# Mixture-of-experts layer: token rows scattered into expert regions, lists loaded plainly, expert outputs added in memory

### Which function is being tuned?

```python
def _L0_ffn_ref(hidden_states, ...):
    router_logits = x @ gate_w.T
    routing_probs = softmax(router_logits)
    topk_w, topk_idx = jax.lax.top_k(routing_probs, K)          # K = 4 of E = 16
    topk_w = topk_w / topk_w.sum(axis=-1, keepdims=True)
    combine = (one_hot(topk_idx, E) * topk_w[..., None]).sum(1)
    shared = _silu_mul(x @ shared_gate_up.T, SI) @ shared_down.T   # SI = 704
    shared = shared * sigmoid(x @ shared_gate_vec.T)
    def step(acc, ew):
        h = _silu_mul(x @ w_gu.T, I)                               # I = 176
        return (acc + h @ w_d.T * cw[:, None], None)
    sparse, _ = scan(step, zeros, (expert_gate_up, expert_down, combine.T))
    return shared + sparse
x = x + _L0_attn_ref(_layernorm(x), ...)
x = x + _L0_ffn_ref(_layernorm(x), ...)
```

### Which lines change?

A token's whole row (256 values of `xn2`, its 16 expert weights, its number: 273 words) is scattered in the dense part into a region per expert, 128 rows per indirect DMA, 16 of them per shared turn as before. The weights of the experts are therefore worked out in the same turn, ahead of the scatter, and ScalarE stages the rows. A list is then 128 consecutive rows, which the sync engine loads with a plain DMA at a row number read into a register. ScalarE multiplies the output by the weight when it leaves PSUM, and GpSimd scatters it with an addition in memory into one of four sums; the first holds the running result, the other three are filled with zeros at the start. The last part loads the four sums and adds them. The region of each expert is closed with 128 padding rows. `xn2` is no longer stored plainly, the table and its load are gone, and ten experts' weights instead of eight fit in buffers that are free early.

```diff
+XW = ID0 + 1
+REGION = TOKENS + P
-EARLY, EARLIER = SD0 // EW, RT0 // EW
+EARLY = (FRONT_W + 5 * KD * CHUNK) // EW
...
             for n, (a, b) in enumerate(PIECES):
-                sp.dma_start(wraw[:, a:b], w1[:, a:b]).then_inc(piece_in[n], 16)
+                sp.dma_start(wraw_c(a, b - a), w1[:, a:b]).then_inc(piece_in[n], 16)
+
+            sp.wait_ge(consts, 1)
+            for other in sums[1:]:
+                sp.dma_start(other[:, :].rearrange("(t p) d -> p t d", p=P),
+                             zeros[:, 0:D].unsqueeze(1).to_broadcast([P, TOKENS // P + 1, D])).then_inc(b_zero, 16)
+            sp.dma_start(sums[0][TOKENS:TOKENS + P, :], zeros[:, 0:D]).then_inc(b_zero, 16)
...
                     sp.wait_ge(*pair_done.before(turn, "W1"))
-                    expert_weights(range(EARLIER))
-                    sp.wait_ge(*pair_full.at(turn, SHARED_UP[-1]))
-                    expert_weights(range(EARLIER, EARLY))
+                    expert_weights(range(EARLY))
+                    sp.wait_ge(fills_set, 1)
+                    for e in range(E):
+                        to = sp.value_load(fill_row[0:1, e:e + 1], min_val=0, max_val=E * REGION - P)
+                        sp.dma_start(xs[bass.ds(to, P), :], zeros[:, :]).then_inc(pads_out, 16)
 
                     sp.wait_ge(*pair_full.at(turn, "D1"))
-                    expert_weights(range(EARLY, EARLY + 3))
+                    expert_weights(range(EARLY, E))
                     store_acc()
-
-                    sp.wait_ge(id_out, scattered(CHUNKS))
-                    sp.dma_start(tab[:, :, :], ids.rearrange("(g p n) o -> p g (n o)", p=P, n=P)).then_inc(table_in, 16)
-                    expert_weights(range(EARLY + 3, E))
...
-                if turn.front:
-                    sp.wait_ge(*norm2.at(turn, "xn2"))
-                    sp.dma_start(xn2_rows[bass.ds(c * CHUNK, CHUNK), :].rearrange("(t p) d -> p t d", p=P),
-                                 xn2[:, :, :]).then_inc(xn2_out, 16)
...
+            def load_list(g, j):
+                row = sp.value_load(list_row[0:1, bass.ds(g * GROUP + j, 1)], min_val=0, max_val=E * REGION)
+                sp.dma_start(xg[:, j, :], xs[bass.ds(row, P), :]).then_inc(got[j], 16)
+
+            def group(g, _):
+                for what, j in ORDER:
+                    if what == "rows" and live_next(g):
+                        sp.wait_ge(xt_full[j], g + 1)
+                        sp.wait_ge(ids_set[j], g + 1)
+                        sp.wait_ge(share_set[j], g + 1)
+                        load_list(g + 1, j)
...
+            for i in range(JOINS):
+                for n in range(SUMS):
+                    sp.dma_start(zin[n][:, i, :], tokens(sums[n], i)).then_inc(z_in[i], 16)
...
+                def stage_rows():
+
+                    act.wait_ge(rows_out, scattered(chunk_of(turn)))
+                    nc.scalar.copy(xrow[:, :, 0:D], xn2[:, :, :]).then_inc(*staged.did(turn, "rows"))
+
+                def odds_exp():
+                    act.wait_ge(*routed.at(turn, "less"))
+                    nc.scalar.activation(odds[:, :], odds[:, :], ACT.Exp).then_inc(*logit_out.did(turn, "exp"))
...
-                        nc.scalar.copy(ysb[:, j, :], scr[:, b, 0:D]).then_inc(y_done[j], 1)
+                        act.wait_ge(*tile_done(share_set, g, j))
+                        nc.scalar.activation(ysb[:, j, :], scr[:, b, 0:D], ACT.Copy, scale=share_now[:, now, j:j + 1]
+                                             ).then_inc(y_done[j], 1)
...
-                V.tensor_copy(take_now[:, j:j + 1], take[:, bass.ds((g + 1) * GROUP + j, 1)]).then_inc(take_set[j], 1)
+                if not isinstance(g, int) or g > 1:
+
+                    dve.wait_ge(y_done[j], g - 1)
+                V.scalar_tensor_tensor(share_of[:, j, :], expert_no[:, :], expert_of[:, bass.ds(g * GROUP + j, 1)],
+                                       xg[:, j, SH0:ID0], ALU.is_equal, ALU.mult, accum_out=share_now[:, now, j:j + 1]
+                                       ).then_inc(share_set[j], 1)
...
+            for i in range(JOINS):
+                dve.wait_ge(z_in[i], 16 * SUMS)
+                for n in (0, 2):
+                    h = V.tensor_tensor(zin[n][:, i, :], zin[n][:, i, :], zin[n + 1][:, i, :], ALU.add)
+                h.then_inc(halves, 1)
+                dve.wait_ge(halves, i + 1)
+                V.tensor_tensor(zin[0][:, i, :], zin[0][:, i, :], zin[2][:, i, :], ALU.add).then_inc(summed, 1)
...
+            def rows_known(turn):
+                apart(pool, routed.at(turn, "id"), shares.at(turn, "share"), staged.at(turn, "rows"))
+
             def scatter(a, b):
 
                 for i in range(a, b):
-                    G.indirect_dma_start(out=ids, out_offset=bass.IndirectOffsetOnAxis(ap=slot_u[:, i:i + 1], axis=0),
-                                         in_=idval[:, i:i + 1], in_offset=None).then_inc(id_out, 16)
+                    G.indirect_dma_start(out=xs, out_offset=bass.IndirectOffsetOnAxis(ap=slot_u[:, i:i + 1], axis=0),
+                                         in_=xrow[:, i // TOPK, :], in_offset=None).then_inc(rows_out, 16)
...
-                G.indirect_dma_start(out=xg[:, j, :], out_offset=None, in_=xn2_rows,
-                                     in_offset=bass.IndirectOffsetOnAxis(ap=take_now[:, j:j + 1], axis=0)).then_inc(got[j], 16)
...
-                G.indirect_dma_start(out=picked, out_offset=bass.IndirectOffsetOnAxis(ap=put_now[:, j:j + 1], axis=0),
-                                     in_=ysb[:, j, :], in_offset=None).then_inc(sent[j], 16)
...
+            def take_ids(g, now, j):
+                free = [(sent[j], (g - 1) * 16)] if not isinstance(g, int) or g > 1 else []
+                apart(pool, (got[j], 16 * (g + 1)), *free)
+                G.tensor_copy(ids_now[:, now, j:j + 1], xg[:, j, ID0:XW].bitcast(U32)).then_inc(ids_set[j], 1)
+
+            def send(g, now, j):
+                before = tile_done(sent, g, j, SUMS)
+                apart(pool, tile_done(ids_set, g, j), tile_done(y_done, g, j),
+                      *([(before[0], before[1] * 16)] if before else []))
+                G.indirect_dma_start(out=sums[j % SUMS],
+                                     out_offset=bass.IndirectOffsetOnAxis(ap=ids_now[:, now, j:j + 1], axis=0),
+                                     in_=ysb[:, j, :], in_offset=None, compute_op=ALU.add).then_inc(sent[j], 16)
```

More of the change, by code:

```diff
@@ L57 @@
 EW = EU + 2 * D
-EARLY, EARLIER = SD0 // EW, RT0 // EW
+SH0 = D
+ID0 = SH0 + E
+XW = ID0 + 1
+REGION = TOKENS + P
+PICKED = 0
+XROWS = E * REGION + P
+SETS = 2
+FRONT_W = RT0
+EARLY = (FRONT_W + 5 * KD * CHUNK) // EW
 RUNS, PEEL = 8, 2
 AHEAD = 11
-SPLIT_FIRST = 12
-PICKS_SET, LISTS_SET = 11, 20
+JOINS = 8
+SUMS = 4
+JT = TOKENS // (JOINS * P)
 assert (GROUPS - 2 * PEEL) % RUNS == 0
@@ L133, with build @@
 assert len(FILLS) % PAIRS == 0
-def build(nc, x, w1, w_up, w_down, out, xn2_rows, acc, ids, picked):
+def build(nc, x, w1, w_up, w_down, out, *scratch):
+    xs = nc.dram_tensor("xs", (XROWS, XW), F32, kind="Internal").ap()
+    sums = [nc.dram_tensor(f"sum{n}", (TOKENS + P, D), F32, kind="Internal").ap() for n in range(SUMS)]
     ctx = ExitStack()
@@ L156, in build @@
         first_slot = sb("first_slot", [P, E], F32)
[L157 to L163, removed]
+        list_no = sb("list_no", [P, 2], F32)
+        em = sb("em", [P, 8, E], F32)
+        em_i = sb("em_i", [P, 2, E], I32)
+        upto = sb("upto", [P, 4, 2 * E], F32)
+        lsum = sb("lsum", [P, 4, 2], F32)
+        expert_no = sb("expert_no", [P, E], F32)
+        packed = sb("packed", [1, GROUPS], F32)
+        whose = sb("whose", [1, GROUPS], I32)
+        list_row = sb("list_row", [1, LISTS], I32)
+        fill_row = sb("fill_row", [1, E], I32)
+        zeros = sb("zeros", [P, XW], F32)
+        kvend = sb("kvend", [P, KD, BATCH], F32)
+        wend = sb("wend", [P, KD, BATCH], F32)
+        st1 = sb("st1", [P, TT, 6], F32)
+        mv1 = sb("mv1", [P, TT, 2], F32)
+        sc1 = sb("sc1", [P, 8, TT], F32)
+        st2 = sb("st2", [P, TT, 6], F32)
+        mv2 = sb("mv2", [P, TT, 2], F32)
+        sc2 = sb("sc2", [P, 4, TT], F32)
+        lg = sb("lg", [P, TT, RW], F32)
+        top8 = sb("top8", [P, TT, 8], F32)
+        rsm = sb("rsm", [P, 4, TT], F32)
+        selb = sb("selb", [P, TT * E], BF16)
+        slot_f = sb("slot_f", [P, TT, TOPK], F32)
+        slot_u = sb("slot_u", [P, TT * TOPK], U32)
+        idval = sb("idval", [P, TT], F32)
+        sig = sb("sig", [P, TT], F32)
+        rt = sb("rt", [P, ROUTE, TT * E], F32)
+        odds = sb("odds", [P, TT * E], F32)
+        picked_odds = sb("picked_odds", [P, TT * E], F32)
+        total = sb("total", [P, 2, TT], F32)
         dense = ExitStack()
-        whi = sb("whi", [P, WCOLS], F32R, dense)
+        whi_f = sb("whi_f", [P, FRONT_W], F32R, dense)
         ksb = sb("ksb", [P, KD, CHUNK], F32, dense)
@@ L172, in build @@
         wsum = sb("wsum", [P, KD, CHUNK], F32, dense)
```

(151 more changed lines are left out.)

223 lines of the change are left out of this document (73 added, 150 removed).

### What did one profiled run look like?

The page is one execution under the profiler, slowest core; times in us unless marked ns, Lnnn a source line. Parts: engine busy times, 40 slices in busy tenths (PEclk is TensorE's granted clock), DMA queues, the critical chain, the costliest instruction groups (busy, mean ns, idle before and its releaser), DMA issues.

```text
span 1200.7 us, 19918 instructions
## 1 busy us (share of the span) xinstructions
PE 934.9 (78%) x5552; PEld 808.7 (67%) x5553; DVE 747.1 (62%) x1917; ACT 494.9 (41%) x1025; POOL 666.8 (56%) x633
## 2 busy tenths in 40 slices
PE   3189996995998999999999751598898888888600
PEld 2177884884886887878878540498788888887500
DVE  4766865864866859678686571554444444444398
ACT  3455335334335354363453241455454545544300
POOL 5052464463466385574764480577777777777500
PEclk9699997997999999999999785699999999999855
DMA  6001009019007031010100668533333333333398
GB/s 254 0 1 37 18 1 33 20 7 28 18 3 33 17 18 35 0 35 17 18 1 18 124 57 130 160 105 103 104 100 105 100 102 104 100 105 100 127 407 311
DMA packets 50016, 91.76 MB, mean 76 GB/s; under 512 B 11265, under 2 KB 32257, under 8 KB 49473
## 3 DMA queue, kind: packets, MB, share of 16 engines
q1 hardware_dynamic: 27376, 49.06, 21.7%
q0 software_dynamic: 18000, 38.10, 10.9%
q10 hardware_dynamic: 4608, 4.20, 1.0%
HBM read 59.54 MB, written 31.78 MB: 76 GB/s over the span
## 4 chain that ended last, share of the span: by engine, by line
issue 28%; POOL 24%; PE 19%; DMA 16%; DVE 9%; ACT 3%; POOLq 0%; SPq 0%; DVEq 0%; ACTq 0%
DMA xg<-xn_rows,take_now 12%; PE ring L460 12%; POOL ids L1376 9%; POOL hid_lo L1321 8%; DVE sums L1263 3%; PE scr L460 3%; POOL res L1369 3%; PE ring L610 3%; DMA ids<-idval,slot_u 2%; POOL picked L1392 1%; DMA ain<-acc 1%; POOL sc L1360 1%; ACT xt_hi L804 1%; POOL sc L1356 1%; PE ring L630 1%
## 5 line engine op out<-in xcount | busy, mean ns | idle before, releaser
L1321 POOL TENSOR_TENSOR hid_lo<-hid,hid_hi 128x512 fp32r<-128x512 f32 x112 | 160.0, 1437 | 205.7 <-ACT hid_hi L702 205.3
L1387 POOL DMA_INDIRECT xg<-xn_rows,take_now x144 | 141.5, 982 | 77.7 <-issue 37.8
L1392 POOL DMA_INDIRECT picked<-ysb,put_now x144 | 142.1, 987 | 47.3 <-issue 33.2
L1376 POOL DMA_INDIRECT ids<-idval,slot_u x128 | 134.1, 1047 | 37.1 <-issue 37.1
L460 PE MATMUL ring<-y_hi,whi 128*128 128x512 f32 x256 | 102.5, 400 | 36.8 <-issue 24.7
L460 PE MATMUL ring<-whi,hid_hi 128*128 128x256 f32 x448 | 127.7, 285 | 2.9 <-POOL hid_lo L1321 2.9
L460 PE MATMUL ring<-feat_hi,whi 128*128 128x512 f32 x288 | 119.1, 413 | 13.3 <-DVE hid L913 10.7
L460 PE MATMUL ring<-wlo,hid_hi 128*128 128x256 f32 x448 | 126.8, 283 | 0.0
L460 PE MATMUL ring<-whi,hid_lo 128*128 128x256 f32 x448 | 126.8, 283 | 0.0
L1230 DVE TENSOR_TENSOR eh<-eg,ring 128x176 f32<-128x176 f32 x144 | 48.6, 338 | 121.8 <-ACT eg L817 121.8
L460 PE MATMUL ring<-feat_lo,whi 128*128 128x512 f32 x288 | 116.3, 404 | 5.5 <-issue 5.5
(11 more groups left out here) (207 smaller groups left out, 2450.6 us busy)
## 6 DMA issues: line engine op xcount, KB each, us to landing
zin<-picked SPq DMA_DIRECT2D x32, 512.0 KB, 12.1
eraw<-w_up SPq DMA_DIRECT2D x16, 352.0 KB, 8.9
xin<-x SPq DMA_DIRECT2D x8, 512.0 KB, 5.6
xn_rows<-xn SPq DMA_DIRECT2D x8, 512.0 KB
acc<-x SPq DMA_DIRECT2D x8, 512.0 KB, 2.9
ain<-acc SPq DMA_DIRECT2D x32, 128.0 KB, 10.3
out<-sums ACTq DMA_DIRECT2D x32, 128.0 KB, 5.7
wraw<-w SPq DMA_DIRECT2D x3, 1024.0 KB, 9.7
```

What stands on the lines that cost most here:

```text
L1321: G.tensor_tensor(hid_lo[:, f, :], hid[:, silu.events[turn.kind].index(event) % 2, :], hid_hi[:, f, :].bitcast(F32), ALU.subtract).then_in ...
L1376: G.indirect_dma_start(out=ids, out_offset=bass.IndirectOffsetOnAxis(ap=slot_u[:, i:i + 1], axis=0), in_=idval[:, i:i + 1], in_offset=None ...
L1387: G.indirect_dma_start(out=xg[:, j, :], out_offset=None, in_=xn2_rows, in_offset=bass.IndirectOffsetOnAxis(ap=take_now[:, j:j + 1], axis=0 ...
L1392: G.indirect_dma_start(out=picked, out_offset=bass.IndirectOffsetOnAxis(ap=put_now[:, j:j + 1], axis=0), in_=ysb[:, j, :], in_offset=None) ...
```

### How long did it take before?

| | |
|---|---|
| time, median of 3 | 1190.78 us (1186.62 to 1191.48) |
| profiled execution, its span | 1200.7 us |
| TensorE busy | 934.9 us (78%) |
| VectorE busy | 747.1 us (62%) |
| GpSimd busy | 666.8 us (56%) |
| ScalarE busy | 494.9 us (41%) |
| moved by DMA | 91.76 MB, 76 GB/s over the span |
| first list rows on TensorE / last expert output in memory | 762 us / 1135 us |
| second load of `x` (chunk 1) | issued at 23.9 us, landed 21.2 us later |

### What was predicted before the run?

TensorE was to pace the expert groups at 9.2 us instead of GpSimd's 10.2. Terms of minus 36, minus 28, minus 12, plus 25 and plus 5 gave minus 46 us; 1140 us was taken, range 1085 to 1220.

### Did it help?

Change in run time: -7.4%.

| | before | after |
|---|---|---|
| time, median | 1189.94 us (1186.62 to 1191.48) | 1101.53 us (1100.45 to 1101.97) |
| ratio | | 0.9265, interval 0.9247 to 0.9282 |
| profiled execution, its span | 1200.7 us | 1099.9 us |
| DMA volume | 91.76 MB | 117.39 MB |

The change saves 88.4 us. The two profiled executions lie 100.8 us apart, because the kernel before varies: it took 1189.9 us in the measurement above and on one chip of the experiments, and 1198.7 us on two other chips. Its profile resembles the latter.

What follows compares the result with a forecast made beforehand.

Steps and rivals of the forecast that it cites:

- Two other terms: In the dense layers: plus 5 us for function loads and row staging, plus 25 us for zeros stalling the first turn.
- the prediction's gains without its costs: The three savings alone: minus 36 us in expert groups, minus 28 between the stages, minus 12 in the last sums.
- Expert part: Expert groups: without the four gathers on GpSimd, TensorE sets the pace, 36 groups at 9.2 instead of 10.2 us, minus 36.
- The feared rival: Expert groups: adding scatters wait for predecessors; at 13 us a group, time about 1270 us; chance of slower 0.23.
- Between the parts: Between dense and expert stages: whole rows replace 4-byte writes, table load goes, six weight loads stop waiting: minus 28 us.
- Dense part: Seven shared turns of the dense layers: extra function loads and row staging, estimated plus 5 us.
- Zeros at the start: First turn: 13 MB of zeros queued before the second chunk of x take 36 us and stall it: plus 25 us.
- Final sums: Last part: four sums read instead of four rows and accumulator, 21 MB instead of 25, half the vector work: minus 12.

### Why the forecast held, and where it was wrong

The kernel became 88.4 us faster, where 50 were forecast (1140 us; the terms add up to 46, so to 1145). The direction and the mechanism of the expert part were right. Two other terms were wrong by 36 and 25 us, both in the same direction. That the time still lies in the range of 1085 to 1220 us is in part luck: the prediction's gains without its costs make 76 us, and what came beyond them came from the dense part, where it expected a loss.

**Main cause.** Two things make up most of the gain. First, GpSimd set the pace of the expert part with eight indirect copies per group of four lists, 10.25 us; with four, TensorE sets it, at 8.9 us for most groups. In the traces the expert part fell from 368.9 to 334.5 us. With the output scatters alone taken off GpSimd, and the gathers left there, the part took 329.1 us and the kernel 1159.0 us instead of 1198.7. Second, the scatters of 4-byte numbers into the compact table slowed the transfers beside them and lengthened the turns of the dense part. With these alone replaced by scattered rows of 1 KB in the kernel before, the first expert product started 45.3 us earlier; the whole change brings 60.0 in the traces. Of the remaining 15 us, by difference, 3 lie in the dense part and 12 between the parts, where the table with its load, the list work behind it and the order of the weight loads changed; no run separates these.

**Expert part: minus 36 forecast, minus 34.4 measured.** The step was that GpSimd's 78 instructions in 100 us, 1.28 us apart, held each group to 10.2 us of which TensorE needs 9.0, and that without the gathers TensorE would set the pace at 9.2. It was sound: the part now takes 9.3 us per group, and TensorE is busy for 97.8 us of 100. The feared rival, an adding scatter that holds the groups up, did not come. The addition is dear on GpSimd (1.56 us against 0.975) and on the DMA engines (share 0.72 against 0.40), but both had room; without it the kernel took 1099.05 us instead of 1101.5. GpSimd's busy share does not show the change of limit: it is 77.1 us of 100 after, and was 76.2 before.

**Between the parts: minus 28 forecast, minus 28.5 measured.** The step was that whole rows land faster than numbers and that nothing waits for the table any more. The size was right. The wait for the last scatters shrank from 18.75 us to 3.82, and the landing of the first list from 8.46 to 2.11; with rows scattered in the kernel before, the last scatters landed after 2.40.

**Dense part: plus 5 forecast for extra function loads and row staging, minus 31.5 measured in the trace.** The failing step was to count only what the change adds, at a price that no row gave, and to take the old turns as they were: the 4-byte writes were charged for the wait behind the last turn alone. The turns were not alike: 77.8, 87.0, 91.5, 81.6, 77.2, 77.3 and 74.9 us. In the second and third the trace shows DMA engines 36 to 43% busy for 18 GB/s, and TensorE standing still: in the second for 10.6 us behind VectorE, in the third in the middle of one accumulation, with no wait that the profile shows:

```profile
279.47 0.39 PE L460 MATMUL ring<-feat_hi,whi 128*128 128x512 f32 x1
285.40 0.59 PE L460 MATMUL ring<-feat_lo,whi 128*128 128x512 f32 x1 [5.54 <-issue]
```

The granted clock was 1.00, its upper level of 2.4 GHz, until TensorE stopped; it fell while TensorE stood still and was 0.50, the lower level of 1.2 GHz, from 284 to 296 us. A matmul of the same size took 0.63 us there instead of 0.39. Over the windows of the two turns the granted clock was 0.92. What held TensorE stays open. Late instructions would fit, but the trace lists no packet of the instruction queues from 178 to 592 us, in long turns or short. After the change the turns are 74.7 to 77.0 us, and the granted clock of such a stretch is 1.00:

```profile
177.50:265.00 87.50, 83.56 (x453) 69.01 (x452) 62.49 (x130) 47.04 (x66) 57.86 (x50) 1.00 0.14 49
```

The added work did not lengthen a turn: with constant rows scattered in the kernel before, without that work, the turns were 77.2 us. The plain store of the normalised rows, which the change leaves out, did not cause the long turns by itself: put back beside the scattered rows, the kernel took 1100.85 us. Whether the numbers would have done harm without that store beside them, no run shows.

Small size alone is not the reason. With 4-byte numbers written 1 KB apart the turns were 77 us and the last scatters landed after 2.12 us, at a DMA share of 0.08. The Trainium skill (DMA: Bandwidth & Descriptors, Specifications) says that transfers below 512 bytes do not reach line rate and make the engine read, modify and write. The run with numbers 1 KB apart shows no harm from that.

With neighbours kept 4 bytes apart and the distance between the experts' lists raised from 16,384 to 102,720 bytes, the turns were 77 us, but the last scatters took 11.72 us. The Trainium skill (DMA: Bandwidth & Descriptors, Latency and other measured facts) reports copies that lose rate when the row pitch is a large power of two: 103 GB/s at 4 MiB, 214 with 4 KiB more. Whether this holds for these scatters the runs do not decide: with another distance than 16 KiB the turns were short, but 4 MiB between the lists, with the numbers 1 KB apart, did no harm.

So the scatter of numbers into the compact table is the cause, and the share of each property (neighbours, distance, the memory region) stays open. One observation any explanation has to meet: size, neighbours and distance were the same in all turns, yet the harm faded. In the kernel before, the loads of `x` landed after these times (us, the last number) in the first to sixth shared turn:

```profile
xin<-x SPq DMA_DIRECT2D x1, 512.0 KB, 3.5
xin<-x SPq DMA_DIRECT2D x1, 512.0 KB, 21.2
xin<-x SPq DMA_DIRECT2D x1, 512.0 KB, 20.1
xin<-x SPq DMA_DIRECT2D x1, 512.0 KB, 12.1
xin<-x SPq DMA_DIRECT2D x1, 512.0 KB, 7.7
xin<-x SPq DMA_DIRECT2D x1, 512.0 KB, 3.6
```

The last scatters, beside the experts' weight loads, again took 18.75 us. No run tests why.

**Zeros at the start: plus 25 forecast, nothing measured.** The step was that 13 MB of zeros, queued between the weights and the second chunk of `x`, would stall the first turn. It failed on a misread number: a landing time of 21.2 us, the longest of all loads of `x`, was put down to the second load, as if that had landed at 45 us. It belongs to the load in the second shared turn, as the rows above show; the two loads of the first 60 us landed after 3.5 us each:

```profile
DMA to landing us min/median/max: 3.5/3.5/3.5
```

The kernel before had its DMA engines idle from 30 to 60 us:

```profile
30.00:60.00 30.00, 5.29 (x19) 3.59 (x18) 23.05 (x29) 13.10 (x16) 0.00 (x0) 0.62 0.00 0
```

The 13 MB of zeros fill that gap. The load of the second chunk of `x` is issued at 49.44 us, lands 6.9 us later and is read at 56.76, so no margin is left. The power operation that opens the first shared turn starts at 100.0 us after and at 100.1 before.

**Final sums: minus 12 forecast, minus 6.4 measured.** The step was that 21 MB are moved instead of 25. The mis-sized term is the volume: 16 of the 32 accumulator loads, 2.1 MB, were already in before this part began. 23.1 MB in 65.5 us before and 21.0 in 59.1 after are 353 and 355 GB/s. The prediction's own numbers did not agree: 61 us at 357 GB/s move 21.8 MB, not 25.

### What carries over to other kernels?

Where an engine that only issues copies has an instruction every 1.28 us without a break, count issues per group before anything else: taking half of them to another queue was worth 34 us here, even though each of those left became 60% dearer. Ask what such an engine's instructions hold back, and not how busy it is. Look at the length of every turn of a loop, not at their mean; here a turn 10 us longer than its twin, at a high DMA share and few GB/s, pointed to a transfer that disturbed others. Before a step is priced, check when each transfer was issued and when it landed; one landing time put to the wrong load cost this forecast 25 us. In this kernel scattered whole rows, or numbers 1 KB apart, did no harm where 4-byte neighbours in a compact table did.

### What did the hardware show that was not expected?

- 128 scattered numbers of 4 bytes per instruction, neighbours in lists 16 KB apart, kept plain loads of 512 KB in flight for up to 21.2 us (3.7 at most with rows of 1 KB instead) and stretched turns of 77 us to 91.5. The same count of 1 KB rows did not. The effect faded from turn to turn, to 3.6 us.
- The adding scatter of 128 rows of 1 KB took GpSimd 1.56 us, the plain one 0.975, and the DMA share of the expert part was 0.72 against 0.40.
- Zeros written from one repeated row of 1 KB per partition moved at about 387 GB/s (from 21 to 54 us after the start).
